# Layer 0 of a compressed interaction network in 19 matmuls a block, with x0 of a group through a scratch in DRAM

## What was changed

The last chunk of layer 0, which held shifts 18 and 19 in 78 rows, now holds shift 19 three times. A third of the 117 rows carries the low weights, the others the high weights; the low part of the product is written over a stretch of 39 rows of the high part, so that one matmul gives all three terms. Shift 18 and pieces of other shifts move into 11 further rows of chunks 1, 2, 4 and 5 and into chunk 3, which makes 27 loads a block in place of 20, each of at most 39 rows. The weights are loaded in pieces to match, 14 for each of the two weight arrays, after the constants and before the weights of layer 1. The rows of a group are stored into a scratch in DRAM, five fields at a time (39 fields, and the first 20 once more behind them), 12 stores a group in place of 39; four loads a group fill x0 to 128 rows, and the shifted copies come from the scratch, but for block 0's. Group 0 is stored into the scratch from x0 after block 0's loads.

```diff
-ROWS_AT = {(1 + i // 7, i % 7): range(5 * i, min(5 * i + 5, NF)) for i in range(8)}
+FIVES = [range(5 * i, min(5 * i + 5, NF)) for i in range(8)]
+STORES = [(f, 0) for f in FIVES] + [(f, NF) for f in FIVES[:4]]
+STORES_AT = {(1, i): STORES[2 * i:2 * i + 2] for i in range(6)}
+X0_AT = (2, 0)
...
+REST = CHUNKS0 - 1
+EXTRA = P - ROWS0
+EXTRA_AT = {1: 18, 2: 21, 4: 28, 5: 29}
+LOW_ROWS = slice(64, 64 + NF)
+def loads0(c):
+    if c == REST:
+        return [(i * NF, 19, NF) for i in range(3)]
+    pieces = []
+    for i in range(3):
+        s = 3 * c + i
+        if s == 10:
+            pieces += [(i * NF, s, 32), (i * NF + 32, 11, 7)]
+        elif s == 11:
+            pieces += [(i * NF, s, 28), (i * NF + 28, 10, 11)]
+        else:
+            pieces.append((i * NF, s, NF))
+    if c in EXTRA_AT:
+        pieces.append((ROWS0, EXTRA_AT[c], EXTRA))
+    return pieces
 def rows0(c):
-    return NF * len(shifts0(c))
+    return P if c in EXTRA_AT else ROWS0
...
+            def copy_first_x0():
+                sp.wait_ge(s_x0, ROUNDS)
+                later = slice(COLS, GCOLS)
+                sp.dma_start(x0_rows[0, 0:NF, :], x0[0][0:NF, :]).then_inc(s_x0rows[0], 16)
+                sp.dma_start(x0_rows[0, NF:NF + SHIFTS, :], x0[0][0:SHIFTS, :]).then_inc(s_x0rows[0], 16)
+                for i, n in ((1, NF), (2, NF), (3, EXTRA)):
+                    sp.dma_start(x0[0][i * NF:i * NF + n, later], x0[0][0:n, later]).then_inc(s_x0full[0], 16)
+
+            def store_rows(g, fields, row):
                 sp.wait_ge(s_gathered[g % 2], 16 * NF * ((g + 1) // 2))
+                sp.dma_start(x0_rows[g, row + fields.start:row + fields.stop, :].rearrange("f (b d) -> b f d", d=D),
+                             gathered[g % 2][:, fields.start:fields.stop, :]).then_inc(s_x0rows[g % 2], 16)
+
+            def load_x0(g):
+                sp.wait_ge(s_x0rows[g % 2], x0_rows_count(g))
                 if g >= 2:
                     sp.wait_ge(s_prods, CHUNKS0 * BLOCKS * (g - 1))
                     sp.wait_ge(s_turned, BLOCKS * (g - 1))
-                for f in fields:
-                    sp.dma_start(x0[g % 2][f:f + 1, :].rearrange("o (b d) -> o b d", d=D),
-                                 gathered[g % 2][:, f, :]).then_inc(s_x0rows[g % 2], 16)
+                for r, n in ((0, NF), (NF, NF), (2 * NF, NF), (ROWS0, EXTRA)):
+                    sp.dma_start(x0[g % 2][r:r + n, :], x0_rows[g, 0:n, :]).then_inc(s_x0full[g % 2], 16)
...
             def load_shifted(k):
...
+                if c == 0 and (blk == 0 or m == 1):
+                    sp.wait_ge(s_x0rows[g % 2], x0_rows_count(g))
+                sp.wait_ge(s_prods, k - SLOTS + 1)
+                for r, s, n in loads0(c):
+                    sp.dma_start(x0_shifted[r:r + n, k % SLOTS, :],
+                                 x0_rows[g, s:s + n, blk * COLS:(blk + 1) * COLS]).then_inc(s_shifted[k % SLOTS], 16)
...
-            for k in range(CHUNKS0 + SLOTS):
-                if k == CHUNKS0:
-                    copy_x0(1)
+            for k in range(CHUNKS0):
                 if k not in ACT_LOADS:
-                    load_shifted(k)
-            copy_x0(2)
+                    load_first_shifted(k)
+            copy_first_x0()
+            for k in range(CHUNKS0, CHUNKS0 + SLOTS):
+                load_shifted(k)
...
 (ScalarE)
             def load_shifted(k):
                 act.wait_ge(s_x0first, 2)
-                for i, s in enumerate(shifts0(k)):
-                    act.dma_start(x0_shifted[i * NF:(i + 1) * NF, k, :],
-                                  x0[0][s:s + NF, 0:COLS]).then_inc(s_shifted[k], 16)
+                for r, s, n in loads0(k):
+                    act.dma_start(x0_shifted[r:r + n, k, :], x0[0][s:s + n, 0:COLS]).then_inc(s_shifted[k], 16)
...
 (VectorE)
-                r = rows0(c)
-                dve.tensor_tensor(prods_lo[k % 2][0:r, :], prods[k % 2][0:r, :], prods_hi[k % 2][0:r, :].bitcast(F32),
+                r = LOW_ROWS if c == REST else slice(0, rows0(c))
+                out = prods_hi if c == REST else prods_lo
+                dve.tensor_tensor(out[k % 2][r, :], prods[k % 2][r, :], prods_hi[k % 2][r, :].bitcast(F32),
                                   ALU.subtract).then_inc(s_low, 1)
...
 (TensorE)
                 pe.wait_ge(s_high, k + 1)
-                pe.matmul(ps_x1[:], w0_hi[0:r, c, :], prods_hi[k % 2][0:r, :], start=(c == 0), stop=False)
-                pe.matmul(ps_x1[:], w0_lo[0:r, c, :], prods_hi[k % 2][0:r, :], start=False, stop=False)
+                if c != REST:
+                    pe.matmul(ps_x1[:], w0_hi[0:r, c, :], prods_hi[k % 2][0:r, :], start=(c == 0), stop=False)
+                    pe.matmul(ps_x1[:], w0_lo[0:r, c, :], prods_hi[k % 2][0:r, :], start=False, stop=False)
                 pe.wait_ge(s_low, k + 1)
-                pe.matmul(ps_x1[:], w0_hi[0:r, c, :], prods_lo[k % 2][0:r, :], start=False,
-                          stop=(c == CHUNKS0 - 1)).then_inc(s_l0, 1)
+                pe.matmul(ps_x1[:], w0_hi[0:r, c, :], (prods_hi if c == REST else prods_lo)[k % 2][0:r, :],
+                          start=False, stop=(c == REST)).then_inc(s_l0, 1)
```

More of the change, by code:

```diff
@@ L68 @@
 Z2_AT = {5 + i: range(13 * i, 13 * i + 13) for i in range(3)}
-def shifts0(c):
-    return range(3 * c, min(3 * c + 3, SHIFTS))
-def rows0(c):
-    return NF * len(shifts0(c))
+REST = CHUNKS0 - 1
[17 more added lines that the diff above has]
+    return pieces
+def rows0(c):
+    return P if c in EXTRA_AT else ROWS0
+MOVED_WEIGHTS = (
+    (0, 3, 0, 3, 71), (71, 3, 32, REST, 7), (78, 3, 78, 3, 28), (106, 3, 2 * NF, REST, 1), (107, 3, 11, REST, 10),
+    (0, REST, NF, REST, NF), (NF, REST, NF, REST, NF), (2 * NF, REST, NF, REST, NF),
+    (ROWS0, 1, 0, REST, EXTRA), (ROWS0, 2, 21, REST, EXTRA),
+    (ROWS0, 4, 2 * NF + 28, 3, EXTRA), (ROWS0 + 3, 5, NF + 32, 3, 7),
+)
+W0_LOADS = 2 + len(MOVED_WEIGHTS)
 def terms_before(c, chunks):
@@ L97, in build @@
         w2 = sb("w2", [P, NF, H])
-        w0_hi = sb("w0_hi", [ROWS0, CHUNKS0, H], F32R)
-        w0_lo = sb("w0_lo", [ROWS0, CHUNKS0, H], F32R)
+        w0_hi = sb("w0_hi", [P, CHUNKS0, H], F32R)
+        w0_lo = sb("w0_lo", [P, CHUNKS0, H], F32R)
         ident = sb("ident", [P, P])
@@ L113, in build @@
         ids = sb("ids", [P, GROUPS, NF], I32)
+        x0_rows = nc.dram_tensor("x0_rows", (GROUPS, NF + SHIFTS, GCOLS), F32, kind="Internal").ap()
         gathered = [sb(f"gathered{i}", [P, NF, D]) for i in range(2)]
-        x0 = [sb(f"x0_{i}", [ROWS0, GCOLS]) for i in range(2)]
-        x0_shifted = sb("x0_shifted", [ROWS0, SLOTS, COLS])
+        x0 = [sb(f"x0_{i}", [P, GCOLS]) for i in range(2)]
+        x0_shifted = sb("x0_shifted", [P, SLOTS, COLS])
         x0_t = [sb(f"x0_t{i}", [P, TILES, NP2]) for i in range(2)]
@@ L121, in build @@
         x2 = sb("x2", [P, TILES, H])
-        prods = [sb(f"prods{i}", [ROWS0, COLS]) for i in range(2)]
-        prods_hi = [sb(f"prods_hi{i}", [ROWS0, COLS], F32R) for i in range(2)]
-        prods_lo = [sb(f"prods_lo{i}", [ROWS0, COLS], F32R) for i in range(2)]
+        prods = [sb(f"prods{i}", [P, COLS]) for i in range(2)]
+        prods_hi = [sb(f"prods_hi{i}", [P, COLS], F32R) for i in range(2)]
+        prods_lo = [sb(f"prods_lo{i}", [P, COLS], F32R) for i in range(2)]
         x1_hi = [sb(f"x1_hi{i}", [P, COLS], F32R) for i in range(2)]
@@ L129, in build @@
         terms = [[sb(f"terms{i}{q}", [P, TERMS + 2, H]) for q in range(2)] for i in range(2)]
-        w0_raw, w0_mirror = (x[0:ROWS0, 0:CHUNKS0, :] for x in terms[0])
-        rows = terms[1][0][0:BLOCK].rearrange("p u h -> p (u h)")[:, 0:ROWS0 * D].rearrange("p (r d) -> p r d", d=D)
+        w0_raw, w0_mirror = (x[:, 0:CHUNKS0, :] for x in terms[0])
+        rows = terms[1][0][0:BLOCK].rearrange("p u h -> p (u h)")[:, 0:P * D].rearrange("p (r d) -> p r d", d=D)
         pair_sums = sb("pair_sums", [P, NP2, GROUP])
@@ L159, in build @@
         s_w0lo = sem("w0_lo_ready")
+        s_w0rest = sem("w0_rest_ready")
+        s_w0zero = sem("w0_rows_zeroed")
         s_bsum = sem("bias_sums_ready")
@@ L168, in build @@
         s_x0rows = [sem(f"x0_rows{i}_stored") for i in range(2)]
-        s_x0full = [sem(f"x0_copies{i}_loaded") for i in range(2)]
+        s_x0full = [sem(f"x0_{i}_loaded") for i in range(2)]
         s_shifted = [sem(f"x0_shifted{i}_loaded") for i in range(SLOTS)]
@@ L224, in first_turned, with x0_count @@
         def first_turned(i):
-            return parts[i][0:ROWS0, 0:BLOCK * D // 2].rearrange("p (d b) -> p b d", b=BLOCK)
+            return parts[i][:, 0:BLOCK * D // 2].rearrange("p (d b) -> p b d", b=BLOCK)
+        def x0_count(g):
+            return 64 * ((g + 1) // 2) if g % 2 else 48 + 64 * (g // 2)
         def x0_rows_count(g):
-            return 16 * NF * ((g + 1) // 2)
+            n = 16 * len(STORES)
+            return n * ((g + 1) // 2) if g % 2 else 32 + n * (g // 2)
         def sum_slot(n):
@@ L253, in shifted_count @@
         def shifted_count(k):
```

(58 more changed lines are left out.)

## The computation

```python
def _cin_layer(X0, Xi, W, b):
    H = W.shape[0]
    F0_, Fi = (X0.shape[1], Xi.shape[1])
    Wr = W.reshape(H, F0_, Fi)
    return jnp.einsum('hjk,bjd,bkd->bhd', Wr, X0, Xi) + b[None, :, None]
...
for W, b in Ws:                       # three layers
    Xi = _cin_layer(X0, Xi, W, b)
    res.append(Xi.sum(axis=2))
...
h = jnp.concatenate([z, dense_ctx], axis=1)
h = jnp.maximum(h @ W_top1 + b_top1, 0.0)
h = jnp.maximum(h @ W_top2 + b_top2, 0.0)
y = h @ W_top3
```

## Where the time went without the edit

| | us |
|---|---|
| time, median of 3 (1294.45 to 1295.49) | 1295.28 |
| the profiled execution, its own time | 1292.95 |
| its span in the profile | 1291.1 |
| TensorE busy in the span | 1242.8 (96%) |
| VectorE busy | 1006.2 (78%) |
| ScalarE busy | 946.5 (73%) |
| GpSimd busy | 939.5 (73%) |
| share of TensorE in the chain that ended last | 89% |

### Profiler output for the unedited kernel

One profiled execution on the slowest core, in us unless ns is written; L12 is line 12 of the kernel. 1 busy time (PEld: TensorE's weight loads), 2 busy tenths in 40 slices (PEclk: granted clock), 3 DMA queues, 4 the chain that ended last, 5 costly groups with the idle time before them and its releaser, 6 DMA issues.

```text
span 1291.1 us, 24212 instructions
## 1 busy us (share of the span) xinstructions
PE 1242.8 (96%) x6963; PEld 1026.3 (79%) x6963; DVE 1006.2 (78%) x2968; ACT 946.5 (73%) x3076; POOL 939.5 (73%) x978
## 2 busy tenths in 40 slices
PE   2598999999999999999999999999999999999998
PEld 1477888888878888888887888888888888888877
DVE  2088999958997689967899588976899678885873
ACT  3076888858887688867888578875888678885873
POOL 7777899957998588966889578985889445552471
PEclk9689999999999999999999999999999999999999
DMA  6146666655665467636656556654666356654350
GB/s 241 33 104 129 122 139 140 128 100 104 148 131 118 84 137 153 137 75 122 143 119 128 108 106 143 135 117 84 140 148 136 74 117 146 129 127 104 70 108 2
DMA packets 107425, 152.73 MB, mean 118 GB/s; under 512 B 57640, under 2 KB 63024, under 8 KB 107036
## 3 DMA queue, kind: packets, MB, share of 16 engines
q0 software_dynamic: 28128, 85.16, 35.8%
q1 hardware_dynamic: 78852, 65.55, 19.1%
q10 hardware_dynamic: 312, 0.48, 0.1%
HBM read 10.22 MB, written 0.00 MB: 8 GB/s over the span
## 4 chain that ended last, share of the span: by engine, by line
PE 89%; POOL 6%; issue 2%; DVE 1%; DMA 1%; ACT 0%; DVEq 0%
PE part L828 22%; PE part L832 21%; PE part L829 21%; POOL gathered L364 6%; PE ps_top L871 5%; PE ps_x L806 4%; PE ps_x L803 4%; PE ps_x L804 4%; PE part L838 2%; PE ps_top L883 1%; PE ps_top L934 1%; PE ps_misc L789 1%; DVE terms L704 1%; DMA terms<-terms 1%; PE ps_top L884 0%
## 5 line engine op out<-in xcount | busy, mean ns | idle before, releaser
L532 ACT ACTIVATE terms<-part,x_t 128x128 f32<-128x128 f32 x2560 | 695.3, 385 | 243.6 <-PE part L832 235.7
L704 DVE SCALAR_TENSOR_TENSOR terms<-part,x_t,terms 128x128 f32<-128x128 f32 x2304 | 634.6, 341 | 169.8 <-PE part L832 166.5
L828 PE MATMUL part<-w_hi,x_hi 128*128 128x512 f32 (+1 forms) x1280 | 510.8, 399 | 5.1 <-ACT terms L532 2.9
L832 PE MATMUL part<-w_hi,x_lo 128*128 128x512 f32 (+1 forms) x1280 | 498.4, 389 | 0.0
L829 PE MATMUL part<-w_lo,x_hi 128*128 128x512 f32 (+1 forms) x1280 | 497.7, 389 | 0.0
L364 POOL DMA_INDIRECT gathered<-in_tbl,ids x312 | 362.6, 1162 | 74.7 <-issue 67.2
L828 PEld LDWEIGHTS part<-w_hi,x_hi 128*128 128x128 f32 x1280 | 241.2, 188 | 67.3 <-DVE terms L704 7.9
L832 PEld LDWEIGHTS part<-w_hi,x_lo 128*128 128x128 f32 x1280 | 241.1, 188 | 52.4 <-DVE x_lo L672 0.3
L829 PEld LDWEIGHTS part<-w_lo,x_hi 128*128 128x128 f32 x1280 | 242.2, 189 | 46.9
L385 POOL TENSOR_TENSOR terms<-terms 128x640 f32<-128x640 f32 x126 | 197.7, 1577 | 88.7 <-DVE prods L659 72.4
L667 DVE TENSOR_TENSOR prods_lo<-prods,prods_hi 117x512 fp32r<-117x512 f32 (+1 forms) x224 | 169.2, 755 | 2.5 <-ACT prods_hi L501 2.4
(11 more groups left out here) (86 smaller groups left out, 930.3 us busy)
## 6 DMA issues: line engine op xcount, KB each, us to landing
terms<-terms POOLq DMA_DIRECT2D x126, 640.0 KB, 6.0
x_shifted<-x SPq DMA_DIRECT2D x634, 78.0 KB
gathered<-in_tbl,ids POOLq DMA_INDIRECT x312, 2.3
x<-x SPq DMA_DIRECT2D x62, 78.0 KB
x<-gathered SPq DMA_DIRECT2D x273, 8.0 KB
pair_sums<-in_w SPq DMA_DIRECT2D x1, 2496.0 KB, 9.9
w<-in_w SPq DMA_DIRECT2D x1, 2496.0 KB
wt<-in_wt SPq DMA_DIRECT2D x1, 768.0 KB
```

The lines of the kernel that those rows point to most:

```text
L532: ins = act.activation(terms[p][q][:, unit(i), :], part[:, k * H:(k + 1) * H], ACT.Copy, scale=x0_t[n % 2][:, 2 * p + q, j:j + 1])
L704: dve.scalar_tensor_tensor(out=total, in0=part_of(n, p, c, q)[:, k * H:(k + 1) * H], scalar=x0_t[n % 2][:, 2 * p + q, j:j + 1], in1=bias1[ ...
L828: pe.matmul(out, hi, w1_hi[:, f, :], start=True, stop=False)
L832: pe.matmul(out, lo, w1_hi[:, f, :], start=False, stop=True).then_inc(s_part, 1)
```

## Forecast, written ahead of the run

TensorE was taken to bound the kernel where the change acts. Two matmuls fewer a block (-14.4 us), a longer start (+6) and small stalls (+0.4) summed to -8, so 1287 us, range 1279 to 1299.

## Timing with the edit

Run time went down by 1.0%.

The changed kernel takes 1280.78 us (1279.35 to 1282.53), against 1294.87 us before. The ratio is 0.990, 95% interval 0.9888 to 0.9912, which is about 13 us less (11.4 to 14.5); the medians, of four executions each, differ by 14.1 us. The forecast was 8 us less. The profiled execution took 1280.66 us; the spans of the two traces differ by 12.2 us (1291.1 and 1278.9).

The account below looks back on a forecast made before the run.

Parts of the forecast that it names:

- two matmuls fewer a block: Last chunk of layer 0, on TensorE: one matmul instead of three in 31 blocks, 62 x 0.232 = 14.4 us less.
- a longer start: Block 0 and first load of block 1: more load issues, x0 transfers and waiting for stores, 6 us added.
- small stalls: An allowance of 0.4 us added to the kernel's time, with no place given.
- added loads of shifted copies: Block 0, SyncE's queue: 18 issues instead of 14 at about 0.92 us each, 3.7 us more.
- transfers of the first group's x0: At the start, after block 0's loads: five issued instead of two, at 0.77 us each, 2.3 us more.
- The way to the other side: SyncE, a group's second block: five-field stores issue five times as long, stalling seven groups some 4 us, about 1315; slower 0.20.
- The other engines' slack: Stretch without top layers: VectorE has 2.5 us and GpSimd 3.1 us to spare in 40; VectorE's work per block unchanged.

## Review

### Why the prediction was right on the whole, and which step failed

The forecast was 1287 us, from two matmuls fewer a block (-14.4 us), a longer start (+6 us) and small stalls (+0.4 us). The kernel went from 1294.87 to 1280.78 us, a ratio of 0.990 (0.9888 to 0.9912): the direction was right and the time lies inside the range, but about 13 us were gained where 8 were forecast. Two terms missed, in opposite directions. The matmuls brought 11.0 us and not 14.4; the rest was forecast to cost 6.4 us and gained some 2. That the sum came so near is in part luck.

**The main cause of the gain is TensorE's two matmuls a block, and the new transfers let it come in.** After the change one matmul of 0.23 us stands where there were three. With two matmuls on zero weights put back into the changed kernel it took 1291.54 us, about 11 us more. But the matmuls alone don't bring it: with the two left out of the kernel before, and the old transfers kept, it took only 4.3 us less (1289.28 us, ratio 0.9967). The new transfers and the new start with 21 matmuls brought 1.9 us (the 1291.54 us, ratio 0.9985). So the parts are not a sum: 4.3 and 1.9 us apart, about 13 together. The profiled executions show the same from the fourth block on, where the start is over: 4.3 us by the matmuls alone, 3.6 by the transfers alone, 12.5 by both. That 12.5 is close to 28 blocks at 0.464 us, 13.0 us, is therefore not the forecast's term come true; 3.6 us of it are there with 21 matmuls as well. What in the transfers brings these 3.6 us was not followed up.

**The step that failed most is the start: "+6 us, all added to the end".** Its size came out nearly right, but by two errors that cancel. The first product of block 1 (the second block) starts 5.55 us later (83.00 instead of 77.45 us). The added loads of shifted copies were counted at 3.7 us and ended only 0.8 us later, as they took 2.05 us longer but began 1.2 us earlier; the transfers of the first group's x0 were counted at 2.3 us and took 5.3 us more (6.85 us instead of 1.53). The other 0.6 us less is in what lies between these issues and the product.

What failed is that the delay would last. At the start of block 1 the changed kernel is 5.5 us behind. One block later it is 0.8 us behind, and two blocks later 0.3. The kernel before lost 4.7 us in block 1 (38.31 us instead of 33.6) in a wait that a later start does not meet. It was a wait for the first folding transfers, which GpSimd issues to add the upper half of ScalarE's terms to the lower half: they were issued at 105.48 us, behind the gathers on GpSimd, and ScalarE stood idle for them for 1.34 and 3.30 us. That this was the wait of block 1 is shown by the run that issued them ahead of nine gathers: block 1 fell to 33.60 us, though block 2, where VectorE now waited for shifted loads, lost as much again and the kernel got no faster (1294.07 us, ratio 1.0003). In that run the gathers, and with them SyncE's stores, also came later, by 3.3 us, so not all of the second wait need have been there before.

The slack alone does not make a later start free. When the loads of block 1 were made later in the kernel before, block 1 gave the delay back and block 2 took 37.45 us instead of 33.98, because the shifted loads stood behind 39 stores of one field on SyncE's queue; the kernel took 4.4 us more (ratio 1.0034, 1.0020 to 1.0048). In the changed kernel the queue is shorter. The 39 stores of the second group held it for 35.6 us before, the twelve in their place for 9.0. The loads of shifted copies are quicker too: three from the scratch are issued in 1.32 us where three from SBUF took 2.44, so that 27 loads a block take an estimated 11.9 us (27 x 0.44) instead of 16.2 (20 x 0.81). With the 39 single stores put back, the kernel took 1289.87 us, some 9 us more; block 2 took 39.91 us and VectorE waited 4.84 us for a shifted load. That run has a wait of 6.0 us for the last stores to land, right ahead of those loads, so it does not show what the number of stores alone is worth.

So the start cost nearly nothing: the wait for the folding transfers that was there before took up the delay, and no load was late in block 2 with the shorter queue that the change itself brings. Which part of the shorter queue is needed for that was not separated. The prediction summed up the first product's delay as if nothing later were waiting already; the chain of waits of the kernel before passes through GpSimd's gathers and then a folding transfer of 9.12 us up to 115 us, and that was there to be read:

```profile
101.57 1.41 POOL gathered L364
106.08 9.12 DMA terms<-terms
```

**The way to the other side did not happen.** It was feared that a store of 640 pieces would take five times as long to issue as one of 128 (3 us). Two of them took 0.95 us. With single stores put back into the changed kernel, five stores of 128 pieces into the same scratch took 2.24 us, so 0.45 us for 128 pieces and 0.48 us for 640: the issue hardly grew with the number of pieces. The Trainium skill, "DMA: Bandwidth & Descriptors", section "Rules for kernel authors", advises coalescing many small transfers into a large one, since below 64 KB one pays mostly overhead. Here the traces agree as far as the issue goes: 0.45 us for a store of 8 KB, 0.48 us for one of 40 KB.

**The other engines' slack was thinner than read.** VectorE was taken to have 2.5 us to spare in 40 and GpSimd 3.1, with VectorE's work unchanged; VectorE's busy time rose by 13.4 us over the whole kernel. GpSimd's gaps between gathers are hardly slack: gathers with nothing to wait for stand 0.30 us apart at the start, and in a block of 33.27 us after the change GpSimd was busy for 31.07 us and the other 2.2 us are such gaps, but for 0.3 us. With the two matmuls left out of the kernel before, three blocks took 36 us while ScalarE waited for GpSimd, 12.4 us in these three and 17.4 us from 140 to 1240 us, against 6.7 us in the changed kernel. In each of the three GpSimd had first waited 0.8 to 1.1 us for a folding transfer, in the changed kernel's blocks of the same place at most 0.2. Why those transfers are late with the old transfers was not settled.

### What to carry to other kernels

- A delay added before a point that already waits for something else costs only what exceeds that wait; read what comes last at the next point where engines wait for each other (here a folding transfer behind a row of gathers) before adding the delay to the end. Then look for the wait behind that one: taking away the folding transfer's wait made the next block 4.7 us longer and gained nothing.
- A queue whose issues stand one behind another is a resource of its own. Add up what stands on it (39 stores took 35.6 us, twelve 9.0) before trusting that loads with a lead of five chunks stay ahead, and look for waits in it: one for stores to land held it for 6.0 us.
- Test parts of a change together as well as alone. Two matmuls fewer were worth 4.3 us with the old transfers and 11 us with the new ones.
- Where TensorE, VectorE and GpSimd are all above 90% in a block, taking work from one of them alone brings a part of the sum.

### What was not expected of the hardware

The time to issue a store into the scratch hardly grew with the number of its pieces: 0.45 us for 128 pieces of 64 B, 0.48 us for 640. And a gather on GpSimd, 0.95 us on average up to 60 us while VectorE had little work, took up to 2.06 us once VectorE worked through its products and terms; in the kernel before one took 2.06 us at 91.39 us. The Trainium skill, "GPSIMD Engine Reference", section "1. Specifications", says that GpSimd shares its SBUF interfaces with VectorE and contends with VectorE instructions that have two SBUF inputs. The traces fit that, but no run here took VectorE's work away to show it.
